# A new order of work on all engines of a decoder layer: the second half of the first queries is turned ahead of the context projections, and constants of a later load stand later

## The chip, the cores and the metric

The kernel runs on one Trainium2 chip, on all 8 NeuronCores. Each core works on one sequence of the batch, and no core talks to another. The metric is the device time of the slowest core in microseconds (us), the median of three runs. The engines are TensorE (PE), VectorE (DVE), ScalarE (ACT), GpSimd (POOL) and SyncE (SP), which issues the loads. Each engine works through its own list of instructions in order, and semaphores tie the lists together.

## The reference

A post-norm decoder layer on x (8, 256, 256) with a context of 64 tokens. Per core it is one sequence of T = 256 tokens and D = 256 features:

```
x = layernorm(x + self_attention(x))          # 16 heads of 16, 4 key heads, rotary turn, causal
x = layernorm(x + cross_attention(x, ctx))    # 16 heads, 64 context keys, mask, clip to +-50,
                                              #   output projected, scaled, layernormed
y = square(relu(x @ up_w)) @ down_w           # 256 -> 1024 -> 256
y = y + (x @ expert_weight) * sum(top_k(x @ gate_w, 2))
x = layernorm(x + layernorm(y))
```

All is in float32. Every layernorm is over the 256 features of a token.

## The kernel before

Tokens are on the 128 partitions, so all work is done for two tiles of tokens, t = 0 and t = 1. Nine loads are issued by SyncE in the order first, second, third (inputs, weights and rotary factors of q, k, v), ctx_pack (the context and its two weights), early (biases, the residual scale, x by tokens), proj, late (the gammas and betas, expert and gate weights), wup and wdn. They all run at once on the DMA engines, so late ones are still under way when the first stages compute.

The order in which each engine does its work is written out by hand, as a list of calls at the end of the engine's block. Each call is a small helper, and the semaphores in the helper say what it waits for. The stages, with the names that matter here:

- **Projection and rotary turn.** project_qkv(t, part) on TensorE, keep_qkv on ScalarE, then turned (GpSimd), turn_cos, turn_sin and turn_add (VectorE). Each value is split into a rounded high part (split_hi, split_k_hi on ScalarE) and the rest (split_lo, split_k_lo on VectorE), so that the turned tiles keep float32 accuracy.
- **Turning to features.** turn_k(t) and turn_q(t, gp) are matmuls against the identity, gp being one half of the heads. keep_k and keep_q copy the result back (ScalarE). project_ctx projects the context's keys and values; its first matmul waits for ctx_pack.
- **Scores for the maxima.** scores_for_max(n), n = 0 to 11, writes scores of some heads; row_max(n) on VectorE reduces them to a maximum per query and writes it into the query's stack. turn_q_max(t, gp) turns the queries again, now with their maximum, which makes the scores come out with it subtracted. keep_q_max copies them.
- **Attention.** scores(n), exps(n) on ScalarE, causal(m) on GpSimd for the diagonal tiles, then sums(t, kt) and values(t, kt), inverse_sums, weighted, residual_out, project_out and the norm: stats and spread (VectorE), inverse_root (GpSimd), first_norm (VectorE).
- **Cross attention.** turn_x1(t), keep_features (ScalarE), project_xq, keep_xq_a and keep_xq_v, cross_scores, cross_exps, clip, cross_sums, cross_values, project_xout, the norms. keep_ctx_keys and keep_ctx_values put the context's keys and values in place ahead of it.
- **FFN.** turn_x2, keep_features, ffn_up in four quarters a tile, relu (ScalarE), square_units (VectorE), square_high (ScalarE) and its rest, square_low_p on GpSimd for tile 0 and square_low_v on VectorE for tile 1; ffn_down_hi and ffn_down_lo; expert(t), top_two, route_weight, third_sum, and the last two norms.

Some work on constants is placed between the stages and isn't tied to a stage's data, only to its load. x_plus_bias adds the output bias to x (needs early). xbo_high and xbo_low split it for residual_out. clip_bounds makes two small constants, from ctx_pack and from early. bias_halves, scaled_bias, bo_high and bo_low follow from them. expert_high and expert_low split the expert's weights (need late), down_high and down_low those of the down projection (need wdn). keep_warm(n) issues n small matmuls whose result nobody reads.

Banks of PSUM are shared between stages. max_banks and exp_banks say in which bank scores_for_max(n) and scores(n) write, max_before and exp_before whose reader must be through first. n = 0 to 3 are the first tile's maxima, four heads each, and n = 4 to 11 the second tile's, two heads each.

## Time and profile before

| what | value |
|---|---|
| median of three runs | 71.79 us (70.69 to 71.99) |
| the profiled execution | 70.31 us |
| its span on the slowest core (core 2) | 68.6 us |
| spans of all cores | 67.8 to 68.6 us |
| busy on core 2 | PE 59.4, DVE 48.5, ACT 34.7, POOL 30.3 us |
| granted TensorE clock | 0.970 to 0.987 of full speed |

The span goes from the first to the last instruction of a core; 1.7 us of the execution lie around it. A busy engine isn't an engine on the path, so the busy times alone don't tell what sets the end: the chain of waits and the timelines do. In a timeline a row gives the start, the time from the start of the first to the end of the last instruction merged in it, the line, what it writes and reads, and in brackets the idle time before it and what ended it. Many helpers share the line of a common one (L857 is every plain copy of ScalarE), so rows are told apart by their tiles.

### The profile page before, as it was taken

The page shows a single profiled execution, that of the slowest core. Times are in us where ns is not written, and L with a number is a line of the kernel's source. Part 1 is how long each engine was busy: PE and PEld are TensorE (multiplying, and loading weights), DVE is VectorE, ACT ScalarE, POOL GpSimd, SP SyncE. Part 2 cuts the span into 40 slices and gives each one's busy share as a digit, 9 for nine tenths or more (in the row PEclk, how much of TensorE's full clock was granted, in tenths as well). Part 3 has the DMA queues.
Part 4 walks back from the last instruction along what each step waited for, and adds up shares of the span by engine and source line. Part 5 has one row for each costly group of instructions (what it writes and reads, how often), then busy time and mean ns, then how long its engine had stood idle before and what let it go on. Part 6 is the DMA issues. An engine that isn't in the chain of part 4 may idle for free.

```text
span 68.6 us, 1581 instructions; the slowest of 8 cores (67.8 to 68.6 us)
## 1 busy us (share of the span) xinstructions
PE 59.4 (87%) x565; PEld 48.3 (70%) x565; DVE 48.5 (71%) x140; ACT 34.7 (51%) x82; POOL 30.3 (44%) x58
## 2 busy tenths in 40 slices
PE   1999997999999999999997997989999999996000
PEld 1999997868657555645576766869989999993000
DVE  3770679498899409357998857793886299988860
ACT  0600389359988998905863042419458583220010
POOL 5910254380019730942863541378339991033300
PEclk9999999999999999999999999999999999999755
DMA  0798899999996100000000000000000000000003
GB/s 0 212 218 200 204 298 275 322 306 316 346 320 267 43 5 0 0 10 0 0 0 0 10 0 0 0 0 10 0 0 5 0 0 0 0 0 0 0 24 129
DMA packets 1593, 6.04 MB, mean 88 GB/s; under 512 B 177, under 2 KB 690, under 8 KB 1330
## 3 DMA queue, kind: packets, MB, share of 16 engines
q1 hardware_dynamic: 1584, 5.94, 29.5%
q8 instruction: 4, 0.07, 0.4%
q14 instruction: 3, 0.02, 0.1%
q10 hardware_dynamic: 2, 0.00, 0.0%
HBM read 5.68 MB, written 0.26 MB: 87 GB/s over the span
## 4 chain that ended last, share of the span: by engine, by line
PE 47%; DVE 21%; DMA 12%; ACT 5%; issue 5%; SPq 2%; POOL 2%; POOLq 1%; DVEq 0%
DMA ctx_pack<-ctx_dram 12%; PE tile_a L703 5%; PE tile_b L560 4%; PE tile_b L594 4%; PE bank_s L551 4%; PE tile_a L560 4%; DVE sx L1158 3%; PE tile_b L703 3%; DVE bn L1109 2%; PE tile_a L528 2%; DVE probs L1193 2%; DVE h_lo L1201 2%; PE bank_kt L496 2%; POOL rstd_r L330 2%; PE bank_warm L468 2%
## 5 line engine op out<-in xcount | busy, mean ns | idle before, releaser
L338 POOL TENSOR_SCALAR_AFFINE_SELECT probs<-probs 128x512 f32<-128x512 f32 x8 | 5.0, 637 | 8.3 <-ACT probs L916 8.2
L349 POOL TENSOR_TENSOR wdn_lo<-wdn,wdn_hi 128x256 fp32r<-128x256 f32 x8 | 5.9, 754 | 2.3 <-ACT wdn_hi L857 2.3
L428 PE MATMUL bank_warm<-warm 128*128 128x128 bf16 x55 | 5.2, 272 | 1.4 <-DVE warm L1267 1.4
L916 ACT ACTIVATE probs<-bank_s 128x512 f32<-128x512 f32 x10 | 5.8, 603 | 0.3 <-PE bank_s L551 0.2
L428 PEld LDWEIGHTS bank_warm<-warm 128*128 128x128 bf16 x55 | 4.6, 126 | 1.5 <-DVE warm L1267 1.4
L1162 DVE RECIPROCAL rec<-tile_b 128x128 f32<-128x128 f32 x4 | 3.7, 939 | 2.8 <-PE tile_b L560 2.8
L1103 DVE TENSOR_REDUCE q_stk<-tile_a 128x2 fp32r<-128x512 f32 (+1 forms) x6 | 4.1, 690 | 1.4 <-PE tile_a L532 1.2
L330 POOL TENSOR_TENSOR rstd_r<-mv_r,neghalf 128x1 f32<-128x1 f32 x4 | 2.2, 552 | 6.4 <-DVE mv_r L1120 6.3
L373 POOL TENSOR_TENSOR x_beta<-x,late 128x256 f32<-128x256 f32 x4 | 3.0, 758 | 3.5 <-DVE x L1128 3.5
L551 PE MATMUL bank_s<-qT,kz 128*128 128x512 f32 x10 | 4.3, 454 | 0.1
L1103 DVE TENSOR_REDUCE q_stk<-tile_b 128x2 fp32r<-128x512 f32 (+1 forms) x6 | 4.1, 686 | 0.2 <-PE tile_b L532 0.2
L319 POOL TENSOR_TENSOR rot_s<-qk,first 128x96 f32<-128x96 f32 (+1 forms) x4 | 1.7, 439 | 5.2 <-ACT qk L857 5.1
L703 PE MATMUL tile_a<-x2T,wup 128*128 128x128 f32 x32 | 4.0, 278 | 0.0
L703 PEld LDWEIGHTS tile_a<-x2T,wup 128*128 128x128 f32 x32 | 3.8, 192 | 0.1
L703 PE MATMUL tile_b<-x2T,wup 128*128 128x128 f32 x32 | 3.9, 275 | 0.0
L1109 DVE BATCH_NORM_STATS2 bn<-tile_b 128x6 f32<-128x256 f32 x4 | 1.7, 430 | 2.9 <-PE tile_b L594 2.9
L703 PEld LDWEIGHTS tile_b<-x2T,wup 128*128 128x128 f32 x32 | 3.7, 192 | 0.0
L857 ACT ACTIVATE x1T<-tile_a 128x256 f32<-128x256 f32 x2 | 0.8, 384 | 5.0 <-PE tile_a L433 5.0
L560 PE MATMUL tile_b<-probs,ones_pad 128*32 128x256 f32 x48 | 3.2, 385 | 0.0
L560 PE MATMUL tile_a<-probs,v_pad 128*32 128x256 f32 x48 | 3.2, 381 | 0.0
L349 POOL TENSOR_TENSOR h_lo<-probs,h_hi 128x256 fp32r<-128x256 f32 x4 | 3.0, 778 | 0.0
L528 PE MATMUL tile_a<-kz,qT 128*128 128x256 f32 (+1 forms) x8 | 2.8, 394 | 0.2 <-ACT qT L857 0.2
(200 smaller groups left out, 183.7 us busy)
## 6 DMA issues: line engine op xcount, KB each, us to landing
wup<-up_dram SPq DMA_DIRECT2D x1, 1024.0 KB, 16.7
wdn<-down_dram SPq DMA_DIRECT2D x1, 1024.0 KB, 18.8
late<-late_dram SPq DMA_DIRECT2D x1, 776.0 KB, 14.3
proj<-proj_dram SPq DMA_DIRECT2D x1, 768.0 KB, 12.0
ctx_pack<-ctx_dram SPq DMA_DIRECT2D x1, 643.5 KB, 8.4
early<-early_dram SPq DMA_DIRECT2D x1, 640.5 KB, 10.1
first<-first_dram SPq DMA_DIRECT2D x1, 352.0 KB, 3.2
out_dram<-out_sb SPq DMA_DIRECT2D x2, 128.0 KB, 2.1
```

The costliest lines, as they stand in the source:

```text
L330: pool.tensor_tensor(rstd[name][:, t:t + 1], mv[name][:, t, 1:2], neghalf[:, :], ALU.pow)._wait_ge(mv_done[name], t + 1).then_inc(rstd_don ...
L338: pool.affine_select(out=tile, in_=tile, compare_op=ALU.is_ge, fill=0.0, base=0, pattern=[[0, R], [1, P]], channel_multiplier=-1)._wait_ge ...
L349: return pool.tensor_tensor(lo, whole, hi.bitcast(F32), ALU.subtract)
L428: filler = nc.tensor.matmul(bank_warm[:, 0:P], warm[:, :], warm[:, :], start=True, stop=True)
L528: part = nc.tensor.matmul(blocks[:, 2 * i:2 * i + 2, :], qT[:, gp, t, r * P:(r + 1) * P], kz[:, 2 * gp:2 * gp + 2, 0:keys], start=(i == 0) ...
L551: nc.tensor.matmul(out_bank[:, :], kz[:, g, kt * P:(kt + 1) * P], qT[:, g // 2, t, :], start=True, stop=True)._wait_ge(qmT_kept, 2 * t + g ...
L560: last = nc.tensor.matmul(out_bank[PAIR * g:PAIR * (g + 1), 0:C * P].rearrange("p (c q) -> p c q", q=P), weights(kt, g)[:, DH * (1 - odd): ...
L703: last = nc.tensor.matmul(up_units(t, j, j + 1), wup[:, c, j * P:(j + 1) * P], x2T[:, t, c, :], start=(c == 0), stop=(c == C - 1))
L916: nc.scalar.activation(probs[:, g, t + kt, :], exp_banks[n][:, :], ACT.Exp, scale=SCALE)._wait_ge(st_done, n + 1).then_inc(exp_done, 1)
L1103: nc.vector.tensor_reduce(q_stk[:, t, first:first + heads, AT_MAX], max_banks[n][:, :].rearrange("p (r k) -> p r k", k=keys), AX.X, ALU.ma ...
L1109: sums = nc.vector.bn_stats(bn[:, NORMS.index(name), t, 0:6], rows_of(name, t))
L1162: nc.vector.reciprocal(rec[:, t, c, :], tile_b[t][:, c * P:(c + 1) * P])._wait_ge(sum_done, t + 1).then_inc(rec_done, 1)
```

## The change

No instruction is added, removed or altered. The lists of four engines are put in another order.

On TensorE turn_q(0, 1) goes ahead of project_ctx, scores_for_max(1) ahead of turn_q(1, 0), and scores(0), scores_for_max(8) and scores(2) each go one place forward; bias_xout(1) stands between the fillers instead of behind them, and expert(0) goes behind the first steps of the down projection. On ScalarE keep_qkv(0, 1) comes second, split_k_hi(1) ahead of keep_k(0), exps(0) ahead of keep_q_max(0, 1); xbo_high, expert_high and down_high, which prepare constants, go to later places, the last two ahead of keep_features of the first x1T; in the FFN, relu(1, 1) goes ahead of the second tile's squares. On VectorE turn_add(0, 1) and split_lo(0, 1) come earlier, split_k_lo(1), clip_bounds and the last two split_lo stand ahead of row_max(0), bo_low behind the weighted rows, and x2_low(1) near the head of the FFN. On GpSimd causal(0) and (1) go ahead of keep_v and x_plus_bias behind causal(5); expert_low goes ahead, the second half of down_low ahead of square_low_p. SyncE's list of loads stays.

```
--- before.py
+++ after.py
@@ -380,16 +380,16 @@
             turned(0, 1)
             turned(1, 0)
             turned(1, 1)
+            causal(0)
+            causal(1)
             keep_v(0)
             keep_v(1)
-            x_plus_bias()
-            xbo_low(0)
-            causal(0)
-            causal(1)
             causal(2)
             causal(3)
             causal(4)
             causal(5)
+            x_plus_bias()
+            xbo_low(0)
             causal(6)
             causal(7)
             xbo_low(1)
@@ -404,16 +404,16 @@
             inverse_root("delta", 0)
             inverse_root("r2", 0)
             plus_beta(x2_beta, x2, "f_beta", 0, x2_done, x2b_done)
+            expert_low(0)
             down_low(4)
+            expert_low(1)
+            inverse_root("delta", 1)
+            plus_beta(x2_beta, x2, "f_beta", 1, x2_done, x2b_done)
             down_low(5)
             down_low(6)
-            inverse_root("delta", 1)
-            plus_beta(x2_beta, x2, "f_beta", 1, x2_done, x2b_done)
-            expert_low(0)
+            down_low(7)
             square_low_p(0, 0)
             square_low_p(0, 1)
-            expert_low(1)
-            down_low(7)
             square_low_p(0, 2)
             square_low_p(0, 3)
             inverse_root("y3", 0)
@@ -748,11 +748,11 @@
             project_qkv(1, 1)
             turn_k(0)
             turn_q(0, 0)
+            turn_q(0, 1)
             project_ctx()
             scores_for_max(0)
-            turn_q(0, 1)
+            scores_for_max(1)
             turn_q(1, 0)
-            scores_for_max(1)
             turn_k(1)
             scores_for_max(2)
             turn_q(1, 1)
@@ -761,13 +761,13 @@
             scores_for_max(4)
             scores_for_max(5)
             scores_for_max(6)
+            scores(0)
             turn_q_max(0, 1)
-            scores(0)
             scores_for_max(7)
+            scores_for_max(8)
             scores(1)
-            scores_for_max(8)
+            scores(2)
             scores_for_max(9)
-            scores(2)
             turn_q_max(1, 0)
             scores_for_max(10)
             scores(3)
@@ -814,9 +814,9 @@
             cross_scores(1, 2)
             cross_scores(1, 3)
             keep_warm(5)
+            bias_xout(1)
             keep_warm(6)
             keep_warm(8)
-            bias_xout(1)
             cross_sums(1)
             cross_values(1)
             turn_x2(0)
@@ -832,9 +832,9 @@
             ffn_up(1, 1)
             ffn_up(1, 2)
             ffn_up(1, 3)
-            expert(0)
             ffn_down_lo(0, 0)
             ffn_down_hi(0, 1)
+            expert(0)
             ffn_down_hi(0, 2)
             ffn_down_hi(0, 3)
             ffn_down_lo(0, 1)
@@ -964,27 +964,24 @@
 
             act.dma_start(bias_w[0:1, :], b_qkv)._wait_ge(bias_zero, 1).then_inc(bias_in, 16)
             keep_qkv(0, 0)
+            keep_qkv(0, 1)
             split_k_hi(0)
             split_hi(0, 0)
-            keep_qkv(0, 1)
             keep_qkv(1, 0)
+            split_hi(0, 1)
             keep_qkv(1, 1)
+            keep_q(0, 0)
+            split_k_hi(1)
             keep_k(0)
-            keep_q(0, 0)
-            split_hi(0, 1)
             split_hi(1, 0)
             split_hi(1, 1)
-            split_k_hi(1)
             keep_q(0, 1)
-            xbo_high(0)
             keep_k(1)
-            xbo_high(1)
             keep_q(1, 0)
             keep_q(1, 1)
             keep_q_max(0, 0)
-            expert_high()
+            exps(0)
             keep_q_max(0, 1)
-            exps(0)
             exps(1)
             exps(2)
             keep_q_max(1, 0)
@@ -992,24 +989,27 @@
             exps(4)
             exps(5)
             keep_q_max(1, 1)
+            keep_ctx_keys()
+            xbo_high(0)
             exps(6)
-            keep_ctx_keys()
             exps(7)
             exps(8)
             exps(9)
+            xbo_high(1)
             bo_high()
             exps(10)
             exps(11)
-            keep_features(x1T, tile_a, 0, x1T_done, x1T_kept)
+            expert_high()
             down_high(0)
-            keep_xq_a(0)
             down_high(1)
             down_high(2)
+            down_high(3)
+            keep_features(x1T, tile_a, 0, x1T_done, x1T_kept)
+            keep_xq_a(0)
             cross_exps(0, 0)
             cross_exps(0, 1)
             cross_exps(0, 2)
             cross_exps(0, 3)
-            down_high(3)
             keep_features(x1T, tile_a, 1, x1T_done, x1T_kept)
             keep_xq_a(1)
             cross_exps(1, 0)
@@ -1018,20 +1018,20 @@
             cross_exps(1, 3)
             keep_features(x2T, tile_a, 0, x2T_done, x2T_kept)
             prime_root()
-            x2_high(0)
             relu(0, 0)
             root("r2")
+            x2_high(0)
             square_high(0, 0)
-            square_high(0, 1)
             keep_features(x2T, tile_a, 1, x2T_done, x2T_kept)
             relu(0, 1)
+            x2_high(1)
+            square_high(0, 1)
             square_high(0, 2)
-            x2_high(1)
+            square_high(0, 3)
             relu(1, 0)
-            square_high(0, 3)
+            relu(1, 1)
             square_high(1, 0)
             square_high(1, 1)
-            relu(1, 1)
             square_high(1, 2)
             square_high(1, 3)
             keep_expert(0)
@@ -1288,31 +1288,31 @@
             nc.vector.memset(bn[:, :, :, 8:9], D * EPS).then_inc(bn_set, 1)
             nc.vector.tensor_copy(ident_r[:, :], ident[:, :])._wait_ge(ident_set, 1).then_inc(rounded_set, 1)
             dve.wait_ge(qkv_in[0], 16)
+            turn_cos(0, 0)
             turn_sin(0, 0)
-            turn_cos(0, 0)
             turn_add(0, 0)
+            turn_cos(0, 1)
             split_k_lo(0)
-            turn_cos(0, 1)
+            turn_sin(0, 1)
+            turn_add(0, 1)
             split_lo(0, 0)
-            turn_sin(0, 1)
+            split_lo(0, 1)
+            turn_sin(1, 0)
             turn_cos(1, 0)
             turn_cos(1, 1)
-            turn_sin(1, 0)
+            turn_add(1, 0)
+            split_k_lo(1)
             turn_sin(1, 1)
-            turn_add(0, 1)
-            turn_add(1, 0)
             turn_add(1, 1)
-            split_lo(0, 1)
+            clip_bounds()
             split_lo(1, 0)
+            split_lo(1, 1)
             row_max(0)
-            split_lo(1, 1)
-            split_k_lo(1)
-            clip_bounds()
             row_max(1)
+            scaled_bias()
+            row_max(2)
             bias_halves()
-            row_max(2)
             row_max(3)
-            scaled_bias()
             row_max(4)
             row_max(5)
             row_max(6)
@@ -1333,9 +1333,9 @@
             inverse_sums(0, 1)
             keep_xq_v(0)
             inverse_sums(1, 1)
-            bo_low()
             weighted(attnT, rec, 0, 1, pv_done, rec_done, attn_done)
             weighted(attnT, rec, 1, 1, pv_done, rec_done, attn_done)
+            bo_low()
             clip(0, 0)
             clip(0, 1)
             clip(0, 2)
@@ -1369,9 +1369,10 @@
             spread("r2", 1)
             inverse_variance("r2")
             second_norm(1)
+            square_units(0, 0)
             x2_low(0)
-            square_units(0, 0)
             square_units(0, 1)
+            x2_low(1)
             square_units(0, 2)
             square_units(0, 3)
             square_units(1, 0)
@@ -1379,11 +1380,10 @@
             square_low_v(1, 0)
             square_low_v(1, 1)
             square_units(1, 2)
+            square_units(1, 3)
+            top_two(0)
             square_low_v(1, 2)
-            top_two(0)
-            x2_low(1)
             route_weight(0)
-            square_units(1, 3)
             square_low_v(1, 3)
             third_sum(0)
             stats("y3", 0)
```

## Rows read from the trace of the kernel before

**Rows 1.** The page's busy slices: tenths of 40 equal slices
```profile
PE   1999997999999999999997997989999999996000
...
PEclk9999999999999999999999999999999999999755
```

**Rows 2.** Spans and granted clocks of the cores
```profile
core 2: 68.6 us, clock 0.970
core 3: 68.2 us, clock 0.983
```

**Rows 3.** The chain on core 2 in time: start us, us, what
```profile
13.38 0.69 DVE q_stk L1103
...
16.12 0.42 ACT xbo_hi L857
...
17.30 0.47 PE tile_a L528
...
24.50 1.00 PE tile_b L560 x16
...
32.16 0.64 PE tile_b L612 x4
...
59.06 0.48 DVE y L1222
```

**Rows 4.** TensorE's timeline, core 2: start us, us, what, [idle before]
```profile
9.83 0.66 PE L496 MATMUL tile_a<-ident_r,q_stk 128*128 128x128 f32 x4
10.85 1.11 PE L468 MATMUL bank_warm<-ctx_pack 128*128 128x64 f32 x8 [0.35 <-DMA ctx_pack<-ctx_dram]
...
15.46 0.75 PE L496 MATMUL tile_b<-ident_r,q_stk 128*128 128x128 f32 x4
16.04 0.45 PE L528 MATMUL tile_b<-kz,qT 128*128 128x256 f32 x2
...
16.36 0.74 PE L496 MATMUL bank_kt<-ident_r,q_stk 128*128 128x128 f32 x4
...
57.84 0.86 PE L730 MATMUL bank_warm<-wdn_hi,h_lo 128*128 128x256 f32 x6
```

**Rows 5.** Timeline of VectorE on core 2
```profile
13.98 0.68 DVE L1079 TENSOR_TENSOR q_stk<-qk_rot,q_stk 128x128 fp32r<-128x128 f32 x1
...
17.94 0.69 DVE L1103 TENSOR_REDUCE q_stk<-tile_a 128x2 fp32r<-128x512 f32 x1 [0.23 <-PE tile_a L532]
...
22.41 0.68 DVE L1103 TENSOR_REDUCE q_stk<-tile_b 128x2 fp32r<-128x512 f32 x1
```

**Rows 6.** First use of early on core 2, then core 3; core 3's scores_for_max(4)
```profile
13.10 1.41 POOL L345 TENSOR_TENSOR x_bo<-early 128x256 f32<-128x256 f32 x2 [2.10 <-DMA early<-early_dram]
...
13.63 1.41 POOL L345 TENSOR_TENSOR x_bo<-early 128x256 f32<-128x256 f32 x2 [3.15 <-DMA early<-early_dram]
...
16.66 0.47 PE L528 MATMUL tile_a<-kz,qT 128*128 128x512 f32 x1 [0.43 <-ACT qT L857]
```

**Rows 7.** Timeline of ScalarE on core 2
```profile
18.15 0.64 ACT L857 ACTIVATE weg_hi<-late 128x528 fp32r<-128x528 f32 x1
...
23.85 0.60 ACT L857 ACTIVATE qT<-bank_kt 128x512 fp32r<-128x512 f32 x1
...
24.82 1.30 ACT L904 ACTIVATE k_bd<-bank_warm,bk_half,ctx_pack 128x64 f32<-128x64 f32 x4
...
28.11 1.09 ACT L916 ACTIVATE probs<-bank_s 128x512 f32<-128x512 f32 x2
31.20 0.38 ACT L857 ACTIVATE x1T<-tile_a 128x256 f32<-128x256 f32 x1 [2.01 <-PE tile_a L433]
...
33.11 1.14 ACT L857 ACTIVATE wdn_hi<-wdn 128x512 fp32r<-128x512 f32 x2
...
55.66 0.60 ACT L933 ACTIVATE probs<-tile_b 128x512 f32<-128x512 f32 x1 [0.28 <-PE tile_b L703]
```

**Rows 8.** VectorE's instructions of line 1201, core 2: ns min/median/max
```profile
L1201 DVE TENSOR_TENSOR h_lo<-probs,h_hi x4: 424/693/1010, 55.2 to 58.7; 128x256 fp32r<-128x256 f32 x4
```

More of the change, by code:

```diff
@@ L382, in _ @@
             turned(1, 1)
+            causal(0)
+            causal(1)
             keep_v(0)
             keep_v(1)
-            x_plus_bias()
-            xbo_low(0)
-            causal(0)
-            causal(1)
             causal(2)
@@ L392, in _ @@
             causal(5)
+            x_plus_bias()
+            xbo_low(0)
             causal(6)
@@ L750, in _ @@
             turn_q(0, 0)
+            turn_q(0, 1)
             project_ctx()
             scores_for_max(0)
-            turn_q(0, 1)
+            scores_for_max(1)
             turn_q(1, 0)
-            scores_for_max(1)
             turn_k(1)
@@ L763, in _ @@
             scores_for_max(6)
+            scores(0)
             turn_q_max(0, 1)
-            scores(0)
             scores_for_max(7)
+            scores_for_max(8)
             scores(1)
-            scores_for_max(8)
+            scores(2)
             scores_for_max(9)
-            scores(2)
             turn_q_max(1, 0)
@@ L816, in _ @@
             keep_warm(5)
+            bias_xout(1)
             keep_warm(6)
             keep_warm(8)
-            bias_xout(1)
             cross_sums(1)
@@ L966, in _ @@
             keep_qkv(0, 0)
+            keep_qkv(0, 1)
             split_k_hi(0)
             split_hi(0, 0)
-            keep_qkv(0, 1)
             keep_qkv(1, 0)
+            split_hi(0, 1)
             keep_qkv(1, 1)
+            keep_q(0, 0)
+            split_k_hi(1)
             keep_k(0)
-            keep_q(0, 0)
-            split_hi(0, 1)
             split_hi(1, 0)
             split_hi(1, 1)
-            split_k_hi(1)
             keep_q(0, 1)
-            xbo_high(0)
             keep_k(1)
-            xbo_high(1)
             keep_q(1, 0)
@@ L984, in _ @@
             keep_q_max(0, 0)
-            expert_high()
+            exps(0)
             keep_q_max(0, 1)
-            exps(0)
             exps(1)
@@ L994, in _ @@
             keep_q_max(1, 1)
+            keep_ctx_keys()
+            xbo_high(0)
             exps(6)
-            keep_ctx_keys()
             exps(7)
@@ L999, in _ @@
             exps(9)
+            xbo_high(1)
             bo_high()
@@ L1002, in _ @@
             exps(11)
-            keep_features(x1T, tile_a, 0, x1T_done, x1T_kept)
+            expert_high()
             down_high(0)
-            keep_xq_a(0)
             down_high(1)
             down_high(2)
+            down_high(3)
+            keep_features(x1T, tile_a, 0, x1T_done, x1T_kept)
+            keep_xq_a(0)
             cross_exps(0, 0)
@@ L1011, in _ @@
             cross_exps(0, 3)
-            down_high(3)
             keep_features(x1T, tile_a, 1, x1T_done, x1T_kept)
@@ L1290, in _ @@
             dve.wait_ge(qkv_in[0], 16)
+            turn_cos(0, 0)
             turn_sin(0, 0)
-            turn_cos(0, 0)
             turn_add(0, 0)
+            turn_cos(0, 1)
             split_k_lo(0)
-            turn_cos(0, 1)
+            turn_sin(0, 1)
+            turn_add(0, 1)
             split_lo(0, 0)
-            turn_sin(0, 1)
+            split_lo(0, 1)
+            turn_sin(1, 0)
             turn_cos(1, 0)
             turn_cos(1, 1)
-            turn_sin(1, 0)
+            turn_add(1, 0)
+            split_k_lo(1)
             turn_sin(1, 1)
-            turn_add(0, 1)
-            turn_add(1, 0)
             turn_add(1, 1)
-            split_lo(0, 1)
+            clip_bounds()
             split_lo(1, 0)
+            split_lo(1, 1)
             row_max(0)
-            split_lo(1, 1)
-            split_k_lo(1)
-            clip_bounds()
             row_max(1)
+            scaled_bias()
+            row_max(2)
             bias_halves()
-            row_max(2)
             row_max(3)
-            scaled_bias()
             row_max(4)
@@ L1371, in _ @@
             second_norm(1)
+            square_units(0, 0)
             x2_low(0)
-            square_units(0, 0)
             square_units(0, 1)
+            x2_low(1)
             square_units(0, 2)
@@ L1381, in _ @@
             square_units(1, 2)
+            square_units(1, 3)
+            top_two(0)
             square_low_v(1, 2)
-            top_two(0)
-            x2_low(1)
             route_weight(0)
-            square_units(1, 3)
             square_low_v(1, 3)
```

24 lines of the change are left out of this document (12 added, 12 removed).

## The prediction

> **What bounds the kernel now.** I read the page's busy slices first. TensorE is busy 9 tenths or more in nearly every slice at a granted clock of 9 tenths or more until its work ends [rows 1]; VectorE and ScalarE each have slices at half and less. So the change can only pay where TensorE stands still or works behind somebody else. The spans of the cores come next: they lie between 67.8 and 68.6 us, core 2 is the slowest [rows 2], and core 3, which matters below, is 0.4 us shorter. Then the chain that ended last on core 2, in order of time [rows 3]. It has four stretches for this change.
>
> (1) Start. The chain leaves the DMA of ctx_pack at 10.80. TensorE issued the turn of the first queries, turn_q(0,0), at 9.83 and had nothing more it was allowed to do before project_ctx at 10.85; it stood still for 0.35 us [rows 4].
>
> (2) From 13.4 to 17.3 the chain isn't TensorE's. It runs VectorE row_max(0) at 13.38, split_lo, split_k_lo, TensorE's turn_k(1), ScalarE's keep_k(1), then xbo_high(1) at 16.12, which nobody needs before 27 us, then keep_q(1,0), and only at 17.30 scores_for_max(4) [rows 3].
>
> (3) From 17.94 on the row maxima are paced by VectorE. row_max(4) to row_max(11) start between 17.94 and 22.41, the last ends at 23.09 [rows 5]; 5.15 us for eight, 0.64 each. The last turn of queries with their maxima, turn_q_max(1,1), wants all twelve. ScalarE is next: sums(0,0) starts only at 24.50 since scores(6) and scores(7) wait for exponentials.
>
> (4) From 24.50 TensorE carries the chain: the first queries' sums, the projection of x1 at 32.16 (project_xq), then the FFN. The end is VectorE's: third_sum(0) at 59.06, the norms, the store.
>
> **The change part by part.** All prices are core 2's, in the profiled execution (70.31 us, of which 68.6 are the span and 1.7 lie around it). It is 1.5 us under the median of the three runs shown, 71.79; I subtract microseconds from the median.
>
> *turn_q(0,1) ahead of project_ctx.* It needs split_lo(0,1), which was held by ScalarE (split_hi(0,1) behind keep_qkv(1,0), keep_qkv(1,1), keep_k(0) and keep_q(0,0)) and by VectorE (four turns ahead of turn_add(0,1)). In the new order keep_qkv(0,1) can start when its matmuls end, about 8.05, the adding turn ends near 9.4, split_hi near 9.8 and split_lo near 10.1. Four turning matmuls take 0.66 us with their tail [rows 4], and some 0.46 of issue. So they fit between 10.3 and 10.8, below the landing of ctx_pack. Price 0 on core 2. Lower bound of the price -0.46 (all of it hidden), upper +0.46 (on a core where ctx_pack is long there; core 0 had no wait at all). The cover is the 0.35 us plus turn_q(0,0)'s own tail. Gain by itself: 0.4.
>
> *split_k_lo(1) and all splits ahead of row_max(0), xbo_high(0) and (1) out of ScalarE's early queue.* Before, split_lo(1,1) took 0.68 us instead of 0.29, beside GpSimd's x_plus_bias of 13.10 to 14.51 [rows 5, 6] (0.29 is the shortest of the four splits; 13.10 plus 1.41). That addition now stands behind causal(5), near 23.5, where VectorE reads PSUM. The first turn that TensorE must wait for is gone. What is late next is **clip_bounds**. It stood behind split_k_lo(1); now it stands ahead of split_lo(1,0), and its second instruction wants early, which lands at 13.1 on core 2 [rows 6]. Queued behind it on VectorE are split_lo(1,0), split_lo(1,1) and row_max(0). VectorE is through with everything else near 12.1, so it waits 1 us: split_lo(1,0) 13.2 to 13.5, split_lo(1,1) to 13.8, row_max(0) to 14.5 instead of 14.07. TensorE meanwhile runs project_ctx, scores_for_max(0) and (1) until 13.8, then turn_q(1,0) and turn_k(1) until 14.5, and scores_for_max(2) finds the maximum that it needs with under 0.1 us to spare. Then come 0.33 for scores_for_max(2), 0.58 for turn_q(1,1) and the same again for scores_for_max(3) and turn_q_max(0,0), the pitches of 15.46, 16.04 and 16.36 in [rows 4]: scores_for_max(4) at 16.3 instead of 17.30. keep_q(1,0) is through at 15.7, so ScalarE doesn't hold it. **Gain 1.0.**
>
> *The stretch of maxima.* VectorE paces it again, so the gain passes on as it is: row_max(4) near 16.9, row_max(11) ends near 22.1. expert_high (0.64, [rows 7]) is gone from ScalarE here, and scores(6) and (7) no longer wait, so sums(0,0) comes near 23.1, 1.4 ahead.
>
> *Where some of it is given back.* ScalarE's queue is the point on which the sum turns. From keep_q_max(1,1), which starts one turn behind row_max(11), at 22.65, it now has to do in one piece: this copy (pitch 0.49), keep_ctx_keys (1.16 from 24.82 to 25.98 before), six exponentials at 0.50 (two took 1.09 with their tail), xbo_high twice and bo_high at 0.31 (0.42 in [rows 3] less the tail of 0.11 that overlaps the next), expert_high 0.55, four down_high at 0.52 (two took 1.14), and only then keep_features of x1T, 0.38. That is 0.49 + 1.16 + 3.00 + 0.93 + 0.55 + 2.08 + 0.38 = 8.6 us, the rest from [rows 7]; x1T is there at 31.25. Before it was there at 31.58 and project_xq started at 32.16, when sums(1,0) was through. TensorE would now reach project_xq at 30.7 to 30.8. It waits about 0.5, and **0.9 of the 1.4 us is left** at project_xq(0,0). The waiting matmul has values(1,0) and cross_scores(0) behind it, and VectorE's keep_xq_v(0) and inverse_sums(1,1) wait for these.
>
> *From x1T to the FFN.* bo_low stands behind the weighted rows and ahead of the clips instead of ahead of both: the same sum. The GpSimd down_low beside it come earlier. down_high(3) had cover. bias_xout(1) now waits after five fillers for the second exponential of the second tile and has fourteen fillers behind it; cross_sums(1) comes 0 to 0.2 later, and what VectorE does for the norm of r2 still ends after it. Price 0, bound +0.1.
>
> *FFN.* ScalarE does relu(1,1) ahead of square_high(1,0). relu(1,1) can't start before 55.66 [rows 7], so the squares of the second tile come at 56.2 to 57.5 instead of 54.7 to 57.0, and VectorE's square_low_v(1,0) waits until 56.6. Against this, of the four square_low_v two took 0.96 and 1.01 us, beside GpSimd's list, and two 0.42 and 0.43 (shortest, median and longest in [rows 8]); the slow two now run after that list has ended, near 56.7, and take about 0.75 together, and x2_low(1) (0.33 in pitch) is off the late list. Worked through from 56.65: two low parts to 57.4, two products to 58.15, top_two, low part, route_weight, low part 0.95: third_sum(0) at 59.1 instead of 59.06. GpSimd has the same seven operations after x2's beta; square_low_p(0,0) ends near 54.6, and TensorE asks for it at 55.4. **Price 0**, from -0.36 (third_sum(0) straight behind the down projection, which ended at 58.70, [rows 4]) to +0.6.
>
> There is one rule of the Trainium skill that speaks against this part. The row shows that low parts on VectorE beside GpSimd's took up to 1.01 us instead of 0.42 [rows 8]. The Trainium skill, SBUF — State Buffer, Who interferes with whom, says that the two share one pair of ports as an exclusive lock and the later one blocks until the first has finished. By that rule x2_low(1), now in the middle of GpSimd's list, makes both later; by my sum this stays hidden, by the other it is the fourth case below.
>
> *Sum on core 2:* 0.9, so a span of 67.7. But the time is that of the slowest core, and cores differ in when early lands. On core 3 it was there only at 13.63 [rows 6]. There split_lo(1,0) starts at 13.7, row_max(0) ends at 14.95 and scores_for_max(4) comes at 16.7, against 16.66 before. Only the part behind the maxima is left to it, 0.2 us, and it ends near 68.0 of 68.2. Core 0, which had no wait for ctx_pack, pays turn_q(0,1) in full and gains 0.4. The slowest core moves from 68.6 to about 68.0: **0.6 us**, 71.2 for the median.
>
> **The rivals.** *ScalarE's list doesn't hold.* If down_high ends before TensorE is through with sums(1,0), the full 1.4 us reach the FFN, and with 0.3 there the time is 70.1 to 70.4. For it: nothing on ScalarE waits for a load by then, so its list may start earlier on cores where early lands sooner. Against it: 8.6 us are a sum of measured pitches.
>
> *Slower: the block in front of x1T.* Place: keep_features of x1T behind five large copies of constants. Price: 8.6 us counted from keep_q_max(1,1), which started at 23.85 before. If nothing is gained by then, because clip_bounds holds the splits where TensorE held them before, x1T comes at 32.5 instead of 31.58 and TensorE starts 0.35 late: 72.15. It decides as soon as less than 0.35 is gained ahead of it, which is where early lands after 13.6 us. For it: core 3 stands just there. Against: seven cores don't.
>
> *The ports decide in the FFN.* x2_low(1) puts 0.4 to 0.7 us into GpSimd's list, which then runs beyond 56.7, and square_low_v(1,0) meets it again: third_sum(0) at 59.7. Half a microsecond of the gain is gone: 71.8.
>
> *Nothing moves.* What was taken off wasn't on the slowest core's path at all: 71.8.
>
> **How the numbers follow.** Forecast 0.46 (71.2; 70.7 to 71.6 alone); first rival 0.22, the slower one 0.14, ports 0.12, nothing 0.06. About 2%, 1.4 us, is what a measurement of this kernel can tell from no change, its three runs spanning 1.3. Only the first rival's better end passes it: faster 0.20. Slower by 2% wants the second rival and a late early together: 0.10. Same 0.70. The range leaves out the ends of both: 70.0 to 72.4.
>
> **What would show it.** Right: no idle of TensorE ahead of project_ctx; VectorE idle near 12.1 to 13.1 ended by early's DMA ahead of clip_bounds; turn_k(1) near 14; scores_for_max(4) near 16.3 on a core like core 2; ScalarE without a gap from 22.6 to 31.2, and TensorE idle half a microsecond in front of project_xq(0,0), ended by ScalarE's x1T; third_sum(0) less than a microsecond ahead of 59.06. Wrong: an x1T that waits for TensorE as before, a square_low_v of 1 us in the FFN, or TensorE idle in front of ffn_down_lo(0,0).

## The result, and the profile after

The changed kernel takes 69.98 us (median of 9 runs, 69.77 to 70.18) and the kernel before, on the same chip, 71.31 us (9 runs, 70.24 to 71.99). The medians aren't the measure here, because several runs of before fell in the slower state of the chip; between undisturbed runs the ratio is **0.9928, interval 0.9901 to 0.9956**, which is 0.5 us less. Run again on another chip (e5 below) it was 0.994, 0.9916 to 0.9964. The forecast was 0.6 us and no change that 2% can show. The saving fits; the absolute 71.2 doesn't, as it was subtracted from a first median of 71.79 that stands 1.5 us above the 70.16 to 70.32 that before takes in the experiments below. Half of the steps were wrong in size or in cause, and two misses of opposite sign, 0.24 and 0.22 us, hid each other: that the sum came out is in part luck.

The page of after, against [rows 1]. The 7 at the seventh place, where TensorE waited for ctx_pack, is gone. The two 7 at the 22nd and 25th are 8, and there are new 8 at the 13th, the 19th and the 24th, the 19th being where TensorE now waits for x1T.

```profile
PE   1999999999998999998998988989999999995000
...
PEclk9999999999999999999999999999999999999955
```

Spans of the cores, against [rows 2]. The slowest is now core 0, with almost the same span, while core 2 is 0.8 us shorter:

```profile
core 0: 68.5 us, clock 0.977
core 1: 68.3 us, clock 0.973
core 2: 67.8 us, clock 0.987
core 3: 68.0 us, clock 0.987
```

The chain that ended last on core 0 (start, us, what), against [rows 3]. VectorE's maximum, keep_k(1), xbo_high and keep_q(1,0) are gone from its early part; TensorE carries it from the first matmul of q to 21 us. In their place stands ScalarE, from k_bd (keep_ctx_keys) to x1T, and after the cross scores two rows of TensorE that were not on it: fourteen fillers (bank_warm L428) and the sums behind them, cross_sums(1) (bank_s L647).

```profile
10.29 0.60 PE tile_a L496 x4
10.89 0.57 PE tile_b L496 x4
11.46 0.89 PE bank_warm L468 x8
...
16.85 0.28 PE tile_a L528
...
23.69 1.28 ACT k_bd L904 x4
...
28.84 0.53 ACT weg_hi L857
29.37 2.08 ACT wdn_hi L857 x4
31.45 0.28 ACT x1T L857
31.73 0.04 issue
31.77 0.71 PE tile_b L612 x4
...
43.33 0.80 PE bank_warm L428 x14
44.13 0.62 PE bank_s L647 x16
44.75 0.02 issue
44.77 0.97 DVE xrec L1166
...
58.76 0.48 DVE y L1222
```

ScalarE's and TensorE's timelines on core 0, against [rows 7] and [rows 4]: the copy that begins the block of constants (23.20), x1T at its end, and what TensorE waited for in front of project_xq.

```profile
23.20 0.60 ACT L857 ACTIVATE qT<-bank_kt 128x512 fp32r<-128x512 f32 x1
```

```profile
31.32 0.40 ACT L857 ACTIVATE x1T<-tile_a 128x256 f32<-128x256 f32 x1
```

```profile
31.77 0.71 PE L612 MATMUL tile_b<-x1T,proj 128*128 128x128 f32 x4 [0.27 <-ACT x1T L857]
```

VectorE's low parts, against [rows 8]. All four square_low_v now take the short time; the two x2_low, which took 0.41 and 0.42 before, take 0.85 and 0.92 beside GpSimd's list:

```profile
L1201 DVE TENSOR_TENSOR h_lo<-probs,h_hi x4: 403/415/446, 56.6 to 58.4; 128x256 fp32r<-128x256 f32 x4
```

```profile
L1205 DVE TENSOR_TENSOR x2T_lo<-x2T,x2T_hi x2: 848/884/920, 51.0 to 52.5; 128x256 fp32r<-128x256 f32 x2
```

**A ledger by stretches.** The time of a core is cut at six marks, read from the timelines of all eight cores. What makes it useful is that every stretch but the first is the same on all cores of a run, to 0.03 us, while turn_k(0) itself comes at times that scatter by about a microsecond. The first stretch depends on when ctx_pack and early land, and differs from core to core. Mean of eight cores, us:

| from | to | before | after |
|---|---|---|---|
| turn_k(0) | end of row_max(11) | 13.46 (12.85 to 13.92) | 12.60 (12.38 to 12.66) |
| end of row_max(11) | project_xq(0,0) | 9.00 | 9.33 |
| project_xq(0,0) | weighted_x(0,1) | 13.83 | 14.06 |
| weighted_x(0,1) | ffn_up(0,0) | 1.31 | 1.32 |
| ffn_up(0,0) | third_sum(0) | 11.82 | 11.60 |

So there is one large entry, -0.86, and two losses, +0.33 and +0.24, and a small gain of 0.22. Together they give -0.51 us. The first entry is not the same for all: 12.85 us was the best core before (core 0) and 13.92 the worst (core 7); after, seven have 12.62 to 12.66 and core 5 has 12.38. Not in the table is the time to turn_k(0), 9.26 us before and 9.52 after in the mean; ahead of it TensorE waited for loads alone, and in the twelve runs of the experiments the mean was 8.8 to 9.6, so I take this as scatter.

This is the ledger of a mean core, and the time is that of the slowest. A core whose TensorE starts late had little to gain at the start: on core 0, with turn_k(0) at 9.79 us before and 9.82 after, the entries are -0.23, +0.33, +0.24 and -0.22, together 0.12 us *more*, and its span went from 68.3 to 68.5 us. What fell is the time of cores like core 2, which was the slowest before with 13.73 us in the first stretch. In the two executions shown the slowest span went only from 68.6 to 68.5; the 0.5 us come from the 9 runs of each. That the mean core's sum is -0.51 too doesn't show where the 0.5 of the slowest core comes from.

### The profile page after: what moved, and what is told of

Its sections match the earlier page's. It is cut to its first block, busy times and chain, and to the rows that moved or that the text cites. A ratio compares the mean times of both kernels' runs of the same rounds, so it can differ in the third digit from the quotient of the medians.

```text
span 68.5 us, 1581 instructions; the slowest of 8 cores (67.5 to 68.5 us)
## 1 busy us (share of the span) xinstructions
PE 59.6 (87%) x565; PEld 48.8 (71%) x565; DVE 47.8 (70%) x140; ACT 34.4 (50%) x82; POOL 30.4 (44%) x58
## 4 chain that ended last, share of the span: by engine, by line
PE 57%; ACT 17%; DVE 15%; issue 4%; POOLq 1%; POOL 1%; DVEq 0%
PE bank_warm L428 7%; ACT probs L916 6%; PE tile_a L703 6%; PE tile_b L703 5%; PE tile_b L594 3%; ACT wdn_hi L857 3%; PE tile_a L528 3%; DVE bn L1109 2%; PE bank_s L551 2%; PE tile_a L455 2%; PE tile_b L528 2%; PE bank_s L455 2%; ACT k_bd L904 2%; PE bank_s L647 2%; DVE sx L1158 2%
## 5 line engine op out<-in xcount | busy, mean ns | idle before, releaser
L428 PE MATMUL bank_warm<-warm 128*128 128x128 bf16 x55 | 5.3, 273 | 1.4 <-DVE warm L1267 1.4
L428 PEld LDWEIGHTS bank_warm<-warm 128*128 128x128 bf16 x55 | 4.6, 126 | 1.6 <-DVE warm L1267 1.4
L1047 DVE TENSOR_TENSOR rot_c<-qk,first 128x192 f32<-128x192 f32 (+1 forms) x4 | 1.3, 352 | 2.7 <-ACT qk L857 2.7
```

Source lines behind the costliest of these rows:

```text
L428: filler = nc.tensor.matmul(bank_warm[:, 0:P], warm[:, :], warm[:, :], start=True, stop=True)
```

## The experiments

Three sets of four, each set on one chip and sharing its runs of before. The ratios of a set are compared with each other; 0.001 is 0.07 us. From set to set they shift by some 0.003.

**Set 1.** e1 puts the block of down_high back:

```
             expert_high()
+            keep_features(x1T, tile_a, 0, x1T_done, x1T_kept)
             down_high(0)
+            keep_xq_a(0)
             down_high(1)
             down_high(2)
-            down_high(3)
-            keep_features(x1T, tile_a, 0, x1T_done, x1T_kept)
-            keep_xq_a(0)
             cross_exps(0, 0)
             ...
             cross_exps(0, 3)
+            down_high(3)
```

> The changed kernel with the four down_high put back behind keep_features of the first x1T. Theory (a ledger of four entries: start gains, ScalarE's block in front of x1T loses 0.33, the fillers around bias_xout(1) lose 0.23, the FFN gains 0.21): TensorE no longer waits in front of project_xq(0,0) (0.27 in the changed kernel), the time from the end of row_max(11) to project_xq falls from 9.33 to about 9.0 us, and the time is 0.33 us under the changed kernel's, a ratio to the kernel before of about 0.988. Rival (the block is harmless, the early gain is used up by something else): 9.33 stays and the ratio is 0.993.

e2 changes TensorE's list alone:

```
             keep_warm(5)
-            bias_xout(1)
             keep_warm(6)
             keep_warm(8)
+            bias_xout(1)
```

> The changed kernel with bias_xout(1) put back behind all nineteen fillers. Theory: the time from the first cross_exps of tile 1 to weighted_x falls from 3.71 to 3.48 us and the time by 0.23 us, a ratio of about 0.990. Rival (my price on record: hidden): 3.71 stays within 0.1 and so does the time, 0.993.

e3 takes back every line of the change that lies in the FFN:

```
 # TensorE
             ffn_up(1, 3)
+            expert(0)
             ffn_down_lo(0, 0)
             ffn_down_hi(0, 1)
-            expert(0)
 # ScalarE: x2_high, square_high and relu(1, 1) as in the kernel before
 # VectorE: x2_low(0), x2_low(1), square_units(1, 3), top_two(0) as in the kernel before
 # GpSimd: expert_low and down_low(5) to (7) as in the kernel before
```

> The changed kernel with the FFN's part of all four lists put back to the order of the kernel before. Theory: the time from the first ffn_up to third_sum(0) goes back from 11.61 to 11.82 us, two square_low_v take about 1 us again, and the time rises by 0.2 us, a ratio of 0.996. Rival (price on record 0, the two effects cancel): 0.993.

e4 is e1, e2 and e3 in one kernel, so that only the start is changed.

> The start alone: all that the change does up to the last exponential, expert_high and bo_low at their new places, while down_high, the fillers and the FFN stand as before. Theory: start gain of 0.85 us with nothing given back, a ratio of 0.988; row_max(11) ends as in the changed kernel, project_xq follows 9.0 us later. Rival (the start gains no more than the 0.5 that the whole change gained): 0.993.

| | ratio to before (interval) | row_max(11) to project_xq | to weighted_x | ffn_up to third_sum |
|---|---|---|---|---|
| e1 | 0.993 (0.9902 to 0.9958) | 9.00 | 14.09 | 11.61 |
| e2 | 0.9933 (0.9902 to 0.9965) | 9.34 | 13.83 | 11.61 |
| e3 | 1.0006 (0.9985 to 1.0026) | 9.34 | 14.06 | 11.82 |
| e4 | 0.9944 (0.9926 to 0.9961) | 9.00 | 13.86 | 11.82 |

Each of the three stretches moved as the ledger says, to 0.03 us, and only the one that was edited. In e1 x1T is no longer held by ScalarE; it waits for TensorE's matmuls that turn x1 again, and TensorE has no wait in front of project_xq. ScalarE's timeline of e1, slowest core:

```profile
28.39 0.66 ACT L857 ACTIVATE weg_hi<-late 128x528 fp32r<-128x528 f32 x1
30.22 0.38 ACT L857 ACTIVATE x1T<-tile_a 128x256 f32<-128x256 f32 x1 [1.17 <-PE tile_a L433]
30.50 0.62 ACT L857 ACTIVATE wdn_hi<-wdn 128x512 fp32r<-128x512 f32 x1
```

In e2 the nineteen fillers run before the exponential is there and are through in time; cross_sums follows the bias at once (TensorE, slowest core of e2). In the changed kernel the same matmuls stood at 42.83, 0.71 behind the start of the first cross exponential, and fourteen fillers came between them and cross_sums.

```profile
42.15 1.24 PE L428 MATMUL bank_warm<-warm 128*128 128x128 bf16 x19
43.20 0.36 PE L589 MATMUL tile_b<-bo_hi,ident_r 128*128 128x256 f32 x1
43.40 0.28 PE L591 MATMUL tile_b<-bo_lo,ident_r 128*128 128x256 f32 x1
43.74 0.64 PE L647 MATMUL bank_s<-sx,ones_bd 128*32 128x128 f32 x16
```

The times fit between the members of the set: e3 to e1 is 0.53 us (0.33 and 0.21 by the stretches), e2 to e1 0.02 (0.10), e4 to e1 0.10 (0.02 less, by the stretches). The absolute ratios missed: I expected 0.988 for e1 and e4 and got 0.993 and 0.9944, and both intervals leave 0.988 out. By the time alone the rivals were as good or better: 0.993 is what they said for e1, e2 and e4. All four lie some 0.003 to 0.006 too high, and the changed kernel itself wasn't in the set, so what each single edit gives back in time is not shown here; the stretches show it. Taking each ratio's microseconds less what the other stretches changed, the start was worth an estimated 0.4 to 0.6 us in this set, and 0.7 to 0.9 in the first comparison and in sets 2 and 3. The first stretch is the one that differs from core to core, but why it was worth less here stays open.

**Set 2.** e5 is the changed kernel without an edit.

> The changed kernel itself, as the yardstick for the others on this chip. Both theories: its stretches as in its first profile (9.33 us from the end of row_max(11) to project_xq, 14.06 from there to weighted_x of tile 1, 11.6 from the first ffn_up to third_sum(0)). The theory of the ledger together with what the first four runs added (on a core whose TensorE starts late, the start gains only 0.25 us, from 12.85 to 12.6 between turn_k(0) and the end of row_max(11)) says a ratio of 0.993 to 0.997; a rival that the first comparison was right for every chip says 0.993 or less.

e6 is e1 and e2 together.

> The changed kernel with down_high behind x1T and with all fillers ahead of bias_xout(1). Theory: both losses are independent and add up, 9.00 us and 13.83 us in the two stretches, 0.57 us under the changed kernel on the same chip, a ratio of about 0.988. Rival (the two losses overlap, mending one hides the other): 0.3 us under it, 0.992.

e7:

```
             turn_q(0, 0)
-            turn_q(0, 1)
             project_ctx()
             scores_for_max(0)
+            turn_q(0, 1)
             scores_for_max(1)
```

> The changed kernel with only turn_q(0,1) put back behind project_ctx and scores_for_max(0). Theory: turn_q(0,1) in front costs 0.53 us on every core whose TensorE is late (project_ctx starts 1.49 us behind turn_k(0) instead of 0.96) and saves the same 0.5 later, so it is worth something only where ctx_pack is waited for: turn_k(0) to the end of row_max(11) stays at 12.6 on late cores and grows by up to 0.4 on cores with a wait; the time moves by 0 to 0.2 us. Rival (the headline edit is what gained): the stretch grows by 0.5 on every core and the time by 0.5 us, a ratio of 1.0.

e8:

```
+            x_plus_bias()
             causal(0)
             ...
             causal(5)
-            x_plus_bias()
             xbo_low(0)
```

> The changed kernel with GpSimd's x_plus_bias put ahead of causal(0), so that it runs when early lands, beside VectorE's last splits. Theory (shared port, by the row of before in which split_lo(1,1) took 0.68 instead of 0.29 us): split_lo or clip_bounds takes up to 0.7 us longer on cores where they meet, row_max(0) comes 0.2 to 0.5 later, and scores_for_max(4) as much where VectorE is what scores_for_max(2) waits for; the time is 0 to 0.4 us longer. Rival (no interplay, what moved out of ScalarE's queue was the whole gain of that edit): no instruction of VectorE takes longer and the time is that of the changed kernel.

| | ratio to before (interval) | turn_k(0) to the end of row_max(11), mean (cores) |
|---|---|---|
| e5 | 0.994 (0.9916 to 0.9964) | 12.61 (12.35 to 12.94) |
| e6 | 0.9871 (0.9847 to 0.9895) | 12.64 (12.63 to 12.66) |
| e7 | 1.002 (1.0001 to 1.0039) | 13.13 (13.07 to 13.43) |
| e8 | 1.0014 (0.9992 to 1.0035) | 13.03 (12.66 to 13.40) |

e6 is 0.48 us under e5, of 0.57 expected. The intervals of the two ratios alone would still allow the rival's 0.3; its stretches, 9.00 and 13.86 us against 9.33 and 14.06, don't. The two losses are independent, and both were real.

**e7 went against my theory.** The stretch grew by 0.45 us on a late core as on the others, and the time by 0.56 us, as the rival said. The reason isn't one that I had listed. A wait of TensorE on core 0 of e7 (line, whom it waited for, us, times, longest):

```profile
PE tile_a L528 <- ACT kz L857: 0.5, 1, 0.5
```

It now waits in front of scores_for_max(0) for ScalarE's keep_k(0), which the change put behind split_k_hi(1); before, that copy was made at 10.36 us on core 0, and TensorE had no such wait. The timelines of the same core:

```profile
12.05 0.75 ACT L857 ACTIVATE kz<-bank_kt 64x256 fp32r<-64x256 f32 x2
```

```profile
10.75 1.05 PE L468 MATMUL bank_warm<-ctx_pack 128*128 128x64 f32 x8
11.64 1.08 PE L473 MATMUL bank_warm<-ctx_pack 128*128 128x256 f32 x4
13.27 0.47 PE L528 MATMUL tile_a<-kz,qT 128*128 128x256 f32 x2 [0.55 <-ACT kz L857]
```

In the changed kernel turn_q(0,1) fills just that half microsecond. Here are the same copy, and TensorE at the same place, on core 0 of the changed kernel: the copy ends at the same time, and TensorE comes to scores_for_max(0) at 13.25 without a wait.

```profile
12.03 0.75 ACT L857 ACTIVATE kz<-bank_kt 64x256 fp32r<-64x256 f32 x2
```

```profile
10.80 0.66 PE L496 MATMUL tile_b<-ident_r,q_stk 128*128 128x128 f32 x4
11.30 1.05 PE L468 MATMUL bank_warm<-ctx_pack 128*128 128x64 f32 x8
12.19 1.08 PE L473 MATMUL bank_warm<-ctx_pack 128*128 128x256 f32 x4
13.25 0.47 PE L528 MATMUL tile_a<-kz,qT 128*128 128x256 f32 x2
```

So the turn in front is free on a late core too, though ctx_pack is there: it stands where TensorE would otherwise wait for keep_k(0). The headline edit and ScalarE's new order belong together: the new order without the turn in front is e7, and on core 0 its stretch, 13.08 us, is longer than the 12.85 of before. The turn in front with keep_k(0) at its old place wasn't run, so what it would cost alone is argued and not shown.

**e8** is 0.52 us over e5, slightly more than the 0 to 0.4 expected. VectorE on core 0 of e8, beside GpSimd's x_bo:

```profile
12.27 0.82 DVE L1066 TENSOR_TENSOR qk_rot<-rot_c,rot_s 128x128 f32<-128x128 f32 x1
13.02 0.14 DVE L1253 TENSOR_SCALAR hi_clip<-ctx_pack 128x1 f32<-128x1 int32 x1
13.08 0.14 DVE L1255 TENSOR_SCALAR rs<-early 128x1 f32<-128x1 f32 x1
13.14 0.89 DVE L1079 TENSOR_TENSOR q_stk<-qk_rot,q_stk 128x128 fp32r<-128x128 f32 x2
```

```profile
12.22 1.46 POOL L345 TENSOR_TENSOR x_bo<-early 128x256 f32<-128x256 f32 x2 [1.48 <-DMA early<-early_dram]
```

The same addition of the rotary turn takes 0.29 us on core 0 of the changed kernel and the two splits 0.60:

```profile
12.62 0.29 DVE L1066 TENSOR_TENSOR qk_rot<-rot_c,rot_s 128x128 f32<-128x128 f32 x1
...
13.25 0.60 DVE L1079 TENSOR_TENSOR q_stk<-qk_rot,q_stk 128x128 fp32r<-128x128 f32 x2 [0.21 <-ACT q_stk L857]
```

ScalarE's queue is the same in both, so this difference is the meeting of VectorE and GpSimd alone: moving x_plus_bias out of this place is worth as much as the turn. On core 0 the stretch grows by only 0.18 us. It grows most, by 0.6 to 0.8 us, on cores 1, 5 and 6, where VectorE waits 0.70 to 1.14 us for early in clip_bounds and then splits just when GpSimd, which waited for the same load, adds; the two splits take 1.01 us on core 1. On core 2, whose TensorE starts last and which is the slowest of e8, it grows by 0.54 us: there two other instructions of VectorE take 0.74 and 0.76 us instead of 0.22 beside GpSimd's. On both, TensorE then waits for row_max(0) in front of scores_for_max(2); on core 1:

```profile
14.64 0.50 PE L528 MATMUL tile_a<-kz,qT 128*128 128x256 f32 x2 [0.45 <-DVE q_stk L1103]
```

The Trainium skill (SBUF — State Buffer, Who interferes with whom) says that a VectorE instruction with two SBUF inputs contends with a GpSimd instruction that reads SBUF, and one with a single SBUF input does not, outside of some modes. The trace agrees in kind: on core 0 VectorE's addition, which starts 0.05 us behind GpSimd's, gets longer by 0.53 us, and the two small instructions with one SBUF input behind it keep their 0.14 us while GpSimd is still at work.

**Set 3**, all on the mended kernel of e6, which e9 repeats.

> The mended kernel of e6 again, as the yardstick of this set. All theories: a ratio of 0.987 give or take 0.003, 9.00 us from the end of row_max(11) to project_xq, 11.60 from the first ffn_up to third_sum(0).

e10:

```
-            clip_bounds()
             split_lo(1, 0)
             split_lo(1, 1)
             row_max(0)
+            clip_bounds()
             row_max(1)
```

> The mended kernel with clip_bounds behind row_max(0), so that VectorE waits for early nowhere ahead of it. Theory now (VectorE has room there, its next split waits for ScalarE in any case): turn_k(0) to the end of row_max(11) stays at 12.6 us on every core and the time doesn't move, 0.987. Rival (the prediction on record: clip_bounds holds the splits on cores where early lands late): the stretch falls by 0.1 to 0.5 on the cores where early lands last, and the time by 0.2 us, 0.984.

e11, ScalarE's list alone (its order of the FFN in the kernel before):

```
             square_high(0, 3)
-            relu(1, 1)
             square_high(1, 0)
             square_high(1, 1)
+            relu(1, 1)
```

and x2_high(0), x2_high(1) and square_high(0, 1) at their old places.

> The mended kernel with only ScalarE's list of the FFN as before: the squares of tile 1 ahead of relu(1,1), while VectorE, GpSimd and TensorE keep the new order. Theory (what the FFN gained is that x2_low(1) left VectorE's late list, and the wait of 1.4 us for h_hi is worth no more than the port lock that it avoids): square_low_v takes 1 us twice again, VectorE no longer waits for ScalarE, and the first ffn_up to third_sum(0) is 11.5 to 11.6. Rival (what gained is that VectorE's low parts no longer meet GpSimd's list): 11.8 us again and 0.2 us more in the time.

e12:

```
             square_units(0, 1)
-            x2_low(1)
             square_units(0, 2)
             ...
             top_two(0)
+            x2_low(1)
```

> The mended kernel with only x2_low(1) put back behind top_two(0). Theory: it adds its pitch, 0.33 us, to the list that ends in third_sum(0): 11.93 us instead of 11.60, and 0.3 us more in the time, a ratio of 0.991. Rival (its place is hidden, the change of ScalarE's order gained): 11.60 stays, 0.987.

| | ratio to before (interval) | the stretch in question |
|---|---|---|
| e9 | 0.9865 (0.9835 to 0.9894) | ffn_up to third_sum 11.61 |
| e10 | 0.9878 (0.9844 to 0.9913) | turn_k(0) to row_max(11) 12.66; e9 12.64 |
| e11 | **0.9843** (0.9817 to 0.987) | ffn_up to third_sum 11.53 |
| e12 | 0.9906 (0.9868 to 0.9944) | ffn_up to third_sum 11.92 |

e10: nothing moved beyond the intervals, and the mean stretch is the same to 0.02 us. In e9 only core 7 lost anything to clip_bounds (12.87 us), so there was little for e10 to win; it shows that the place costs no time here, not that it never costs a core anything. With clip_bounds behind the maximum, VectorE still waits ahead of its last splits, and for ScalarE (core 7 of e10):

```profile
13.19 0.60 DVE L1079 TENSOR_TENSOR q_stk<-qk_rot,q_stk 128x128 fp32r<-128x128 f32 x2 [0.34 <-ACT q_stk L857]
13.96 0.69 DVE L1103 TENSOR_REDUCE q_stk<-tile_a 128x4 fp32r<-128x512 f32 x1 [0.17 <-PE tile_a L532]
14.57 0.14 DVE L1253 TENSOR_SCALAR hi_clip<-ctx_pack 128x1 f32<-128x1 int32 x1
```

e12 adds its 0.31 us to the stretch, on all eight cores, and 0.3 to the time, where the two intervals overlap: x2_low(1)'s new place is what the FFN gained, though it takes 0.92 us there instead of 0.41. e11 is 0.15 us under e9, its stretch 0.08 shorter, inside both intervals. One square_low_v takes 0.96 us again, where I expected two, and ScalarE no longer holds them. The change of ScalarE's order in the FFN gained nothing: the -0.22 of the ledger is -0.31 for x2_low(1) and +0.08 for ScalarE's order. In e11 third_sum(0) waits for TensorE's down projection, so VectorE's list no longer ends last. VectorE on e11's slowest core:

```profile
54.44 1.43 DVE L1201 TENSOR_TENSOR h_lo<-probs,h_hi 128x256 fp32r<-128x256 f32 x2
...
58.01 0.48 DVE L1222 SCALAR_TENSOR_TENSOR y<-moe,route,bank_warm 128x256 f32<-128x256 f32 x1 [0.31 <-PE bank_warm L730]
```

e11 has the lowest time of the study, not clearly below e9's: 69.18 us against 70.32 for before on its chip, 1.1 us less, all of it by order.

Of the start only turn_q(0,1) and x_plus_bias were taken back singly. What the moved splits of ScalarE and VectorE, xbo_high, expert_high and TensorE's other moves are worth each was not tested.

## Why the prediction held, and which steps failed

- **Start, gain 1.0 on core 2.** The size was right for such a core (13.73 us from turn_k(0) to the end of row_max(11) before, 12.63 after), and so was VectorE's pace in the row maxima (the last ends 5.79 us behind scores_for_max(4) before and 5.76 after). Right too: no wait for ctx_pack on seven cores of eight.
- **The price of turn_q(0,1) on a late core, up to 0.46, was wrong.** project_ctx does start 1.49 us behind turn_k(0) instead of 0.96. But I overlooked keep_k(0), which the change itself made late, so there was a hole to fill (e7). A late core gained 0.23 in the stretch, 12.85 to 12.62, core 0 of before being the one that had lost nothing. I had 0.4 gained for core 0 in the end; by its ledger it lost 0.12.
- **clip_bounds as what is late next: the mechanism is there, the price isn't.** The wait came as forecast where early is late against the core's own start. VectorE on core 3 of after, against [rows 6]:

```profile
11.96 0.15 DVE L1253 TENSOR_SCALAR hi_clip<-ctx_pack 128x1 f32<-128x1 int32 x1
13.11 0.15 DVE L1255 TENSOR_SCALAR rs<-early 128x1 f32<-128x1 f32 x1 [1.01 <-DMA early<-early_dram]
```

  row_max(0) then ended at 14.27, and TensorE came to scores_for_max(2) at 14.32: the spare of under 0.1 us that I had worked out for core 2 was enough for this core, whose stretch is 12.66 like the others'. What decides is how long behind the core's own turn_k(0) early lands, and I had taken one execution's landing as a property of core 3: GpSimd's first use of it came 4.8 us behind turn_k(0) before, VectorE's 3.9 after. On core 0, a late one, VectorE was through only at 12.9, early had landed, and its next split waited 0.21 for ScalarE. Where the use of early came later than 4 us, the price was real, also without a wait for ctx_pack: core 7 of e9 (4.1 us, stretch 12.87 instead of 12.62), core 4 of e3 (4.25 us, 13.02) and core 5 of e7 (4.6 us, 13.43 instead of e7's 13.08); with such a wait too, core 7 of e3 has 13.49. These are early starters, 0.4 to 0.8 us below the slowest span of their run, so it doesn't show in the time. So core 3 as the core that gains nothing failed, and e10 shows no gain in time from moving clip_bounds.
- **sums(0,0) 1.4 ahead failed.** From the end of row_max(11) to sums(0,0) there are 1.33 us in both kernels: scores(7) still waits for the exponential of scores(5), which moved up no more than the rest did. So 0.4 of gain weren't there: the exponentials, and not expert_high in ScalarE's list, set the distance.
- **ScalarE's block, 8.6 us from keep_q_max(1,1) to the end of x1T.** Measured 23.20 to 31.72, 8.5. TensorE waited 0.27 for it; by the stretch it cost 0.33, and e1 gave this back in the stretch. I had 0.9 left of 1.4 at project_xq(0,0); on core 2 it is 1.10 less 0.33, 0.77. With the missing 0.4 TensorE came later to the block and so waited less for it: the two misses offset each other.
- **bias_xout(1), price 0, bound 0.1, was the mis-sized term: 0.24.** I had taken its delay to be below VectorE's norm of r2; but inverse_xsums(1) waits for cross_sums, which started 0.2 later. The chain of before goes through VectorE's norm there, that of after through the fillers and the sums. e2 gave the stretch 0.23 back.
- **FFN, price 0.** Measured -0.22, inside its bounds; square_low_v(1,0) started at 56.58, where I had 56.6. x2_low(1) off the late list paid (e12). GpSimd's list didn't run on into the second tile's low parts, so the fourth case didn't occur, though x2_low did take 0.92 us.
- **Which core sets the time.** I let core 3 limit the gain, for a reason that was wrong. What the start did was to take most of the spread away, 12.85 to 13.92 before, 12.38 to 12.66 after; in other executions with the same start single cores still took up to 13.49. In the execution shown the four slowest cores, 0, 1, 4 and 7, are the four with the latest turn_k(0), 9.57 to 9.95 us, and a core that starts so late is not helped by the change as it stands. That the sum of 0.6 came near 0.5 by way of core 3 is luck. How much of the 0.4 to 0.5 us each core contributes isn't settled, because before has one profiled execution with its own scatter of starts.

Of the rivals, the one on the slower side needed the gain ahead of ScalarE's block to be under 0.35 us. It was more on all but the latest starters; on cores 0 and 1 it was 0.23 and 0.29, and by the stretches project_xq(0,0) came 0.04 to 0.1 us later than before, as that rival says, though because they had little to gain and not because early was late; that ScalarE's list wouldn't hold fell with the 0.27 us of TensorE's wait; that nothing moves, with the ratio, whose interval ends at 0.9956.

## What to carry to other kernels

Cut a core's time at marks that every core has, and compare stretches, not ends: here the stretches behind the first agreed to 0.03 us where the time of the slowest core scattered by 0.3 and more, and each edit showed in its own stretch alone. But add the stretches up for the late cores too, not only for the mean one, since the latest core sets the time. A list of constants moved out of a busy stretch has to land where its engine has room until the next result that somebody waits for; the four copies moved here were cheap behind x1T and cost 0.33 us in front of it. And before an edit is priced, look whether another edit of the same change makes the hole that it fills: a turn in front of the projection starts the projection 0.5 us later, and that cost nothing here because keep_k(0) came late.

## What the runs showed of the hardware that was not expected

TensorE doesn't start alike on all cores. In one execution of the changed kernel turn_k(0) came between 9.10 and 9.95 us (core 2 and core 4), in the other profiled ones but one between 8.2 and 10.0. On the late ones more of the first matmuls ran at half pace: on core 0 of the changed kernel four bias matmuls followed each other at 0.32 us (two took 0.83 us with their tail), on core 2 at 0.16 (0.49 for two). The granted clock is shown as 1.00 in that stretch on both cores, so whether it was the clock isn't shown. No order in this study touches that, and by the ledger it now has a large part in which core is the slowest.
